# A list scheduler's table of lengths and distances renewed, and masked copies of VectorE written on two tensors

## The chip, the cores and the metric

The kernel runs on one core of a Trainium2 chip. The time is the device time of one execution in microseconds; the kernel before is given as the median of three runs, and one further execution was taken with the hardware profiler. Lower is better.

## What is computed

The input is `x` of 8 batches of 512 tokens by 256 features, in float32. A feed-forward block, an attention block and the same feed-forward block again are added to it one after the other:

```python
x = x + 0.5 * ffn(layernorm(x)); x = x + attn(layernorm(x)); x = x + 0.5 * ffn(layernorm(x))

def ffn(x):   # D = 256, 16 heads of 16, latent 64, 8 experts
    h = rmsnorm(x, gamma1)
    q = (h @ Wq + bq).reshape(b, t, 16, 16)
    k, v = split(((h @ Wdown + bdown) @ Wup + bup).reshape(b, t, 16, 32))
    att = softmax(einsum('bthd,btgd->bthg', q, k) / 4)     # among the 16 heads of one token
    x = x + einsum('bthg,btgd->bthd', att, v).reshape(b, t, 256) @ Wo + bo
    h2 = rmsnorm(x, gamma2)
    gate = softmax(h2 @ Wg + bg)
    return x + einsum('btd,edf,bte->btf', h2, We, gate)     # all 8 experts for every token

def attn(x):  # 8 heads of 32; the softmax runs over the heads, not over the keys
    scores = einsum('bngh,bmgh->bnmg', q, k) / 16
    return einsum('bnmg,bmgh->bngh', softmax(scores, axis=-1), v)
```

## The kernel before, in words

**Jobs.** The feed-forward block is run sixteen times: jobs 0 to 7 are the batches of the first pass, jobs 8 to 15 those of the second. A job has 512 tokens, in four tiles of 128 or two pairs of tiles. Each product is made of three products of rounded parts (`_hi` and `_lo`), six matmuls of 512 columns for most steps. Between the two passes stands the attention, 64 units of 256 queries by 128 keys, whose softmax over heads needs one pass of VectorE over all scores for the maximum (L1093), one for the sum (L1099), one of ScalarE for the exponential (L1288) and one of GpSimd for the division (L1463).

**Steps of a feed-forward job**, with the engine and the line: stats (VectorE, L914), norm (GpSimd, L1344 to L1351), xs (GpSimd, L1382), hT (TensorE transposes, L664), hT_hi and hT_lo (ScalarE L1146, VectorE L937), down (TensorE), la_hi, la_one, la_lo, q and kv (TensorE), q_turn and kv_turn (VectorE transposes, L952 and L964/L966), and then the small attention inside each token: **expand** writes keys and values into the tile `kvx`, four copies of each with all but one quarter of the rows masked to zero. Its eight masked copies are divided as "VPAAVPAV": three on VectorE (expand_V, L969), two on GpSimd (expand_P, L1390), three on ScalarE (expand_A, L1165). Then scores (TensorE, L613, 64 records of 64 columns), top (VectorE, L978 and L982), exp (ScalarE), turn_probs (TensorE), at (ScalarE, L1180), attend (TensorE, L624, 64 records of 68 columns), mult (VectorE, L992 and L994), turn_out (TensorE), out_turn (VectorE, L1003), oT, oT_hi, oT_lo (L1008), wo, x1 (VectorE, L1014), square, rms2, xs2, half (L1019), h2T, h2_hi, h2_lo (L1027), gate, gateT and gate_soft (L1046 to L1055). Last come 16 expert steps of six matmuls (L448), whose results alternate between VectorE (add, L1067) and ScalarE (y, L1238), and ysum on GpSimd. scores and attend are the two steps that use quarters of the array's columns; I call them the narrow steps.

**What sets the order.** `all_steps` lists every step with its engine, an assumed length in ns and the steps it follows. `all_orders` is a list scheduler: it plays the steps in time, each engine takes of what could start now the one with the highest rank (the longest way to the end of the program, plus 10000 for jobs 0, 1, 8 and 9), and the sequence that results is the order in which each engine's instructions are written. It also gives out the PSUM banks. On the chip no scheduler runs: each engine works its list from top to bottom and waits on semaphores. Between engines the planner assumes a fixed distance of 150 ns, and it holds one resource "port" for all of GpSimd's steps and for half, split_lo and expand_V of VectorE, so that in the plan these never overlap. The attention's steps are chained in a line fixed by `attention_plan`; only what stands between them is free.

**Weights.** They are loaded at the start, rounded by ScalarE (split_hi) and their rests subtracted by VectorE (split_lo, L886; for the biased matrix also L928 and L930) or GpSimd (rest_lo L1318, we_lo L1372, eight pieces of 1.26 us).

## Time and profile before

| | us |
|---|---|
| median of 3 runs (lowest, highest) | 1077.26 (1076.44, 1080.48) |
| the profiled execution | 1075.92 |
| its span, first to last instruction | 1073.8 |
| TensorE busy | 1008.5 (94%) |
| VectorE busy | 864.4 (80%) |
| GpSimd busy | 746.5 (70%) |
| ScalarE busy | 648.4 (60%) |

The time outside the span is 2.1 us. The first pass fills about 0 to 387 us, the attention 387 to 727, the second pass the rest, with some overlap at both seams. Busy times count an instruction from its start to its end, and matmuls overlap, so a stretch in which TensorE is busy all the time may still hold waits shorter than one matmul; for those the distances between starts are read.

### The profile page before, as it was taken

The page shows a single profiled execution, that of the slowest core. Times are in us where ns is not written, and L with a number is a line of the kernel's source. Part 1 is how long each engine was busy: PE and PEld are TensorE (multiplying, and loading weights), DVE is VectorE, ACT ScalarE, POOL GpSimd, SP SyncE. Part 2 cuts the span into 40 slices and gives each one's busy share as a digit, 9 for nine tenths or more (in the row PEclk, how much of TensorE's full clock was granted, in tenths as well). Part 3 has the DMA queues.
Part 4 walks back from the last instruction along what each step waited for, and adds up shares of the span by engine and source line. Part 5 has one row for each costly group of instructions (what it writes and reads, how often), then busy time and mean ns, then how long its engine had stood idle before and what let it go on. Part 6 is the DMA issues. An engine that isn't in the chain of part 4 may idle for free.

```text
span 1073.8 us, 28494 instructions
## 1 busy us (share of the span) xinstructions
PE 1008.5 (94%) x11320; PEld 782.7 (73%) x11320; DVE 864.4 (80%) x1356; ACT 648.4 (60%) x1347; POOL 746.5 (70%) x743
## 2 busy tenths in 40 slices
PE   4789999999999989999999999877999999999997
PEld 3577888788788776666666666456878788788785
DVE  7888788787877459999999999988877787786852
ACT  4565564565654447777777777557654555655642
POOL 7667476675763449889889889995865574664544
PEclk9899999999999999999999999999999999999999
DMA  6110000000000000000000000000000000000000
GB/s 201 63 49 2 2 2 1 3 1 2 2 2 1 1 2 1 2 2 2 2 2 2 2 2 2 2 2 2 2 21 2 22 4 19 22 1 22 22 1 40
DMA packets 8410, 14.29 MB, mean 13 GB/s; under 512 B 2516, under 2 KB 6102, under 8 KB 8280
## 3 DMA queue, kind: packets, MB, share of 16 engines
q1 hardware_dynamic: 8280, 12.47, 3.5%
q8 instruction: 92, 1.51, 0.6%
q14 instruction: 38, 0.31, 0.1%
HBM read 8.28 MB, written 4.19 MB: 12 GB/s over the span
## 4 chain that ended last, share of the span: by engine, by line
PE 81%; DVE 8%; issue 5%; POOL 3%; ACT 1%; POOLq 0%; DVEq 0%; ACTq 0%
PE psum L448 54%; PE psum L816 5%; PE psum L826 5%; PE psum L842 4%; PE psum L613 3%; PE psum L624 3%; DVE late L1099 3%; DVE oT L1093 2%; PE psum L727 1%; PE psum L742 1%; PE psum L718 1%; PE psum L708 1%; PE psum L664 1%; DVE hT L1085 1%; POOL kvx L1463 1%
## 5 line engine op out<-in xcount | busy, mean ns | idle before, releaser
L448 PE MATMUL psum<-we,h 128*128 128x512 f32 x1536 | 396.6, 402 | 0.3 <-DVE X L1067 0.3
L448 PEld LDWEIGHTS psum<-we,h 128*128 128x128 f32 x1536 | 275.9, 188 | 59.4 <-issue 2.4
L1238 ACT ACTIVATE late<-psum,gate 128x256 f32<-128x256 f32 x256 | 107.2, 471 | 140.9 <-PE psum L448 96.2
L1421 POOL TENSOR_TENSOR late<-late 128x512 f32<-128x512 f32 x64 | 82.5, 1289 | 147.8 <-ACT late L1238 147.8
L1067 DVE SCALAR_TENSOR_TENSOR X<-psum,gate,X 128x256 f32<-128x256 f32 x256 | 122.8, 480 | 60.3 <-PE psum L448 48.3
L1288 ACT ACTIVATE kvx<-psum 128x1024 f32<-128x1024 f32 x128 | 131.3, 1026 | 64.3 <-PE psum L826 64.1
L1093 DVE TENSOR_REDUCE oT<-psum 128x128 fp32r<-128x1024 f32 x128 | 154.6, 1220 | 16.5 <-PE psum L816 16.1
L1099 DVE TENSOR_REDUCE late<-kvx 128x256 f32<-128x2048 f32 x64 | 145.7, 2277 | 0.0
L1463 POOL TENSOR_TENSOR kvx<-kvx,late 128x2048 f32<-128x2048 f32 x32 | 125.7, 3928 | 20.7 <-ACT late L1295 20.7
L1463 POOL TENSOR_TENSOR late<-kvx,late 128x2048 f32<-128x2048 f32 x32 | 125.2, 3914 | 15.8 <-ACT late L1295 15.8
L826 PE MATMUL psum<-oT,neg_id 128*128 128x512 f32 x256 | 89.1, 429 | 15.2 <-DVE oT L1093 14.6
L1165 ACT ACTIVATE kvx<-kvcs,mask 128x512 f32<-128x512 f32 x96 | 63.5, 741 | 6.8 <-PE psum L624 3.4
L826 PEld LDWEIGHTS psum<-oT,neg_id 128*128 128x128 f32 x256 | 40.5, 188 | 31.4 <-DVE oT L1093 22.3
L969 DVE TENSOR_SCALAR kvx<-kvcs,mask 128x512 f32<-128x512 f32 x96 | 63.0, 710 | 0.2
L1390 POOL TENSOR_SCALAR kvx<-kvcs,mask 128x512 f32<-128x512 f32 x64 | 47.1, 750 | 17.9 <-PE psum L624 10.7
L1180 ACT ACTIVATE at<-psum 64x256 f32<-64x256 f32 x128 | 48.5, 379 | 14.6 <-PE psum L708 13.3
L816 PEld LDWEIGHTS psum<-late 32*128 32x128 f32 x1024 | 37.1, 187 | 27.3 <-issue 27.3
L816 PEld LDWEIGHTS psum<-kvcs 32*128 32x128 f32 x1024 | 36.7, 185 | 26.6 <-issue 23.9
L1426 POOL TENSOR_TENSOR X<-X,late 128x256 f32<-128x256 f32 x64 | 47.2, 737 | 9.5 <-DVE X L1067 0.4
L448 PEld LDWEIGHTS psum<-wq,hT 128*128 128x128 f32 x384 | 50.7, 192 | 2.5
L816 PE MATMUL psum<-kvcs 32*128 32x128 f32 x1024 | 49.3, 295 | 3.1 <-ACT kvx L1288 2.2
L448 PE MATMUL psum<-wq,hT 128*128 128x256 f32 x384 | 51.2, 283 | 0.0
(153 smaller groups left out, 2010.3 us busy)
## 6 DMA issues: line engine op xcount, KB each, us to landing
X<-in_L_attn_hidden_states SPq DMA_DIRECT2D x8, 512.0 KB, 5.8
out<-X SPq DMA_DIRECT2D x8, 512.0 KB, 2.7
X<-in_L_ffn_We SPq DMA_DIRECT2D x2, 1024.0 KB, 10.6
kvx<-in_L_ffn_Wq SPq DMA_DIRECT2D x1, 256.0 KB, 3.0
kvx<-in_L_ffn_Wup SPq DMA_DIRECT2D x2, 128.0 KB, 3.1
kvx<-in_L_ffn_Wo SPq DMA_DIRECT2D x1, 256.0 KB, 4.2
X<-in_L_attn_Wk SPq DMA_DIRECT2D x1, 256.0 KB, 2.9
X<-in_L_attn_Wq SPq DMA_DIRECT2D x1, 256.0 KB, 3.2
```

The source lines that it names most:

```text
L448: ins = e.matmul(out_ap, l, r, start=(n == 0 and not opened), stop=(n == len(terms) - 1), skip_group_check=opened)
L816: ins = e.matmul(psum[:, pair(half) + bank, n * HQN:(n + 1) * HQN], qk[b % 2][rows, 1, hg, m * P:(m + 1) * P], qk[b % 2][rows, 0, hg, q0:q ...
L826: ins = e.matmul(psum[:, bank, :].rearrange("p (g n) -> p g n", n=HQN), neg_id[:, :], mr[g // 2 % 2][:, queries(g)].unsqueeze(1).to_broadc ...
L969: expand(e, k, "V", lambda o, src, m_: e.tensor_scalar(o, src, m_, None, ALU.mult))
L1067: e.scalar_tensor_tensor(out=xi, in0=psum[:, u % 3, w * D:(w + 1) * D], scalar=gate[k % 2][:, i, 2 * n + w:2 * n + w + 1], in1=xi, op0=ALU ...
L1093: e.tensor_reduce(mr[g // 2 % 2][:, queries(g)], heads(g), AX.X, ALU.max).then_inc(a_max, 1)
L1099: e.tensor_reduce(rec[u % 2][:, :], a_ex[u % EXR][:, :, :], AX.X, ALU.add).then_inc(a_total, 1)
L1165: expand(e, k, "A", lambda o, src, m_: e.activation(o, src, ACT.Copy, scale=m_))
L1238: e.activation(y[:, n // 2 * 2 + w, :], psum[:, u % 3, w * D:(w + 1) * D], ACT.Copy, scale=gate[k % 2][:, i, 2 * n + w:2 * n + w + 1]).the ...
L1288: e.activation(a_ex[u % EXR][:, queries(g), :], heads(g), ACT.Exp, scale=float(D) ** -0.5).then_inc(a_exp, 1)
L1421: own.step(e.tensor_tensor(y[:, 0:2, :], y[:, 0:2, :], y[:, 2:4, :], ALU.add))
L1463: e.tensor_tensor(prob[u % 2][:, :, :].rearrange("p g n -> p n g"), a_ex[u % EXR][:, :, :], rec[u % 2][:, :].unsqueeze(2).to_broadcast([P, ...
```

## The change

The first part renews the numbers of the planner. Nearly all lengths get new values (expand_V from 1900 to 1750, expand_P from 1600 to 1450, expand_A from 2150 to 1880, xs2 from 2000 to 1600, norm from 2400 to 2730, and so on); no step is added or removed and no dependency changed. The one distance of 150 ns becomes a table by pair of engines. The port is dropped. A change between narrow and other steps on TensorE gets a price, and narrow steps that can follow each other are preferred. A table of constants by kind of step is added to the rank. Cut to its core:

```diff
-        put("DVE", 1800, ("stats", s), ...
-        put("POOL", 2400, ("norm", s), ("stats", s))
+        put("DVE", 1730, ("stats", s), ...
+        put("POOL", 2730, ("norm", s), ("stats", s))
...
-            for w, engine, ns in (("V", "DVE", 1900), ("P", "POOL", 1600), ("A", "ACT", 2150)):
+            for w, engine, ns in (("V", "DVE", 1750), ("P", "POOL", 1450), ("A", "ACT", 1880)):
...
+LAG = {"PE": {"ACT": 260, "DVE": 255, "POOL": 300}, "ACT": {"DVE": 140, "PE": 250, "POOL": 180},
+       "DVE": {"ACT": 120, "PE": 140, "POOL": 205}, "POOL": {"ACT": 75, "DVE": 75, "PE": 185, "SP": 0}, "SP": {}}
+NARROW = ("scores", "attend")
+SOONER = {"h2_lo": 35200, "add": 24800, "h2T": 20800, "gateT": 17300, "gate_copy": 10500, "wo": 3200, "down": 2100, "x1": 800,
+          "gate_exp": -200, "ysum": -1100, "q": -1600, "xs": -2200, "turn_probs": -3200, "kv_turn": -3600, "expand_A": -5600,
+          "scores": -5700, "mult": -23000}
+FIRST = {0: 10000, 7: 10000}
+SAME = 8000
...
-        if job in (0, 1, B, B + 1):
-            rank[p] += 10000
+        rank[p] += SOONER.get(p[0], 0) + FIRST.get(job % B if job >= 0 else job, 0)
...
-    def port(p):
-        return steps[p][0] == "POOL" or p[0] in ("half", "split_lo", "expand_V")
-        start = max(ready[steps[p][0]][p], free[steps[p][0]], free["port"] if port(p) else 0)
+        start = max(ready[steps[p][0]][p], free[steps[p][0]])
+    def change(p):
+        narrow = p[0] in NARROW
+        return 0 if steps[p][0] != "PE" or narrow == state["narrow"] else 140 if narrow else 100
...
-        p = max((q for q in ready[engine] if possible(q) <= now), key=lambda q: rank[q])
+        suits = lambda q: SAME if engine == "PE" and state["narrow"] and q[0] in NARROW else 0
+        p = max((q for q in ready[engine] if possible(q) <= now), key=lambda q: rank[q] + suits(q))
...
-        end[p] = now + steps[p][1]
+        end[p] = now + steps[p][1] + change(p)
```

The second part changes three instructions of each pair of tiles, 96 in all. The mask is one column per quarter, repeated over the tile:

```diff
                 elif name == "expand_V":
-                    expand(e, k, "V", lambda o, src, m_: e.tensor_scalar(o, src, m_, None, ALU.mult))
+                    expand(e, k, "V", lambda o, src, m_: e.tensor_tensor(o, src, m_.unsqueeze(2).to_broadcast([P, NR, HD]), ALU.mult))
```

What this does to the order is shown at three places. First, TensorE in the middle of the first pass, at the start of the experts of job 3 or 4 (kvx and qc are the scores, we the experts, wg the gate, ct the gate's transpose, the late tiles transposes, kvx and at the attend step). Before:

```order
L448 MATMUL psum<-we,h 128x512 x6
L448 MATMUL psum<-h,wg 8x512 x6
L613 MATMUL psum<-kvx,qc 32x64 x32
L755 MATMUL psum<-ident,ct 128x8 x4
L664 MATMUL psum<-ident,xs 128x128 x4
L448 MATMUL psum<-we,h 128x512 x6
L708 MATMUL psum<-ident,late 128x128 x4
L448 MATMUL psum<-we,h 128x512 x6
```

After (its lines are 15 higher):

```order
L463 MATMUL psum<-we,h 128x512 x12
L463 MATMUL psum<-h,wg 8x512 x6
L463 MATMUL psum<-we,h 128x512 x12
L770 MATMUL psum<-ident,ct 128x8 x4
L628 MATMUL psum<-kvx,qc 32x64 x64
L463 MATMUL psum<-we,h 128x512 x18
L723 MATMUL psum<-ident,late 128x128 x4
```

The two scores steps of a job, one before the first expert and one between gate and gateT, now stand one behind the other. Over the whole program the 64 narrow steps stood in 64 separate groups, and now stand in 49.

Second, VectorE at the very start, from the first statistics on (wd, wq and wu are weights' rests, hT, la, qc and kvcs the first steps of job 0). Before:

```order
L886 TENSOR_TENSOR wq<-kvx,wq 128x512
L914 BN_STATS bn_raw<-X 128x6 x4
L918 BN_AGGR mv<-bn_raw 128x2 x4
L937 SCALAR_TENSOR_TENSOR hT<-psum,gam,hT 128x256 x4
L928 TENSOR_SCALAR h<-h,row 2x512
L930 TENSOR_TENSOR wu<-kvx,h 2x512
L886 TENSOR_TENSOR wu<-kvx,wu 64x512
L944 SCALAR_TENSOR_TENSOR la<-psum,bdn,la 64x256
L952 STREAM_TRANSPOSE qc<-psum 128x16x32
L944 SCALAR_TENSOR_TENSOR la<-psum,bdn,la 64x256
```

After:

```order
L901 TENSOR_TENSOR wq<-kvx,wq 128x512
L943 TENSOR_SCALAR h<-h,row 2x512
L945 TENSOR_TENSOR wu<-kvx,h 2x512
L901 TENSOR_TENSOR wu<-kvx,wu 64x512
L929 BN_STATS bn_raw<-X 128x6 x4
L933 BN_AGGR mv<-bn_raw 128x2 x4
L952 SCALAR_TENSOR_TENSOR hT<-psum,gam,hT 128x256 x4
L959 SCALAR_TENSOR_TENSOR la<-psum,bdn,la 64x256
L967 STREAM_TRANSPOSE qc<-psum 128x16x32
L979 STREAM_TRANSPOSE kvcs<-psum 128x16x32
L981 STREAM_TRANSPOSE kvcs<-psum 128x16x32
L984 TENSOR_TENSOR kvx<-kvcs,mask 128x32x16 x3
```

The three instructions for the weight wu have moved ahead of the statistics of job 1 and of the first hT, and the first expand_V ahead of the second half of job 0. A little later on the same engine stood (top, mult, the expand_V of pair 2, out_turn):

```order
L992 RECIPROCAL rc<-psum 128x32
L994 TENSOR_TENSOR late<-psum,rc 128x512
L969 TENSOR_SCALAR kvx<-kvcs,mask 128x32x16 x3
L1003 STREAM_TRANSPOSE late<-psum 128x16x2x16
L964 STREAM_TRANSPOSE kvcs<-psum 128x16x32
L966 STREAM_TRANSPOSE kvcs<-psum 128x16x32
L1008 TENSOR_TENSOR oT<-psum,oT 128x2x256
```

and now stands:

```order
L1007 RECIPROCAL rc<-psum 128x32
L1009 TENSOR_TENSOR late<-psum,rc 128x512
L959 SCALAR_TENSOR_TENSOR la<-psum,bdn,la 64x512
L967 STREAM_TRANSPOSE qc<-psum 128x16x32
L1018 STREAM_TRANSPOSE late<-psum 128x16x2x16
L979 STREAM_TRANSPOSE kvcs<-psum 128x16x32
L981 STREAM_TRANSPOSE kvcs<-psum 128x16x32
L1023 TENSOR_TENSOR oT<-psum,oT 128x2x256
L984 TENSOR_TENSOR kvx<-kvcs,mask 128x32x16 x3
```

The out_turn of pair 0 no longer stands behind the expand_V of pair 2 but ahead of it, and so does oT_lo.

Third, VectorE at the seam from the attention to the second pass (L1093 and L1099 are the attention's maxima and sums). Before:

```order
L952 STREAM_TRANSPOSE qc<-psum 128x16x32
L914 BN_STATS bn_raw<-X 128x6 x4
L918 BN_AGGR mv<-bn_raw 128x2 x4
L964 STREAM_TRANSPOSE kvcs<-psum 128x16x32
L966 STREAM_TRANSPOSE kvcs<-psum 128x16x32
L937 SCALAR_TENSOR_TENSOR hT<-psum,gam,hT 128x256 x2
L1099 TENSOR_REDUCE late<-kvx 128x256
L944 SCALAR_TENSOR_TENSOR la<-psum,bdn,la 64x256
L952 STREAM_TRANSPOSE qc<-psum 128x16x32
L969 TENSOR_SCALAR kvx<-kvcs,mask 128x32x16 x3
```

After:

```order
L967 STREAM_TRANSPOSE qc<-psum 128x16x32
L1108 TENSOR_REDUCE oT<-psum 128x128
L979 STREAM_TRANSPOSE kvcs<-psum 128x16x32
L981 STREAM_TRANSPOSE kvcs<-psum 128x16x32
L1108 TENSOR_REDUCE oT<-psum 128x128
L952 SCALAR_TENSOR_TENSOR hT<-psum,gam,hT 128x256 x2
L1114 TENSOR_REDUCE late<-kvx 128x256 x2
L959 SCALAR_TENSOR_TENSOR la<-psum,bdn,la 64x256
L967 STREAM_TRANSPOSE qc<-psum 128x16x32
L929 BN_STATS bn_raw<-X 128x6 x4
L933 BN_AGGR mv<-bn_raw 128x2 x4
L984 TENSOR_TENSOR kvx<-kvcs,mask 128x32x16 x3
```

Job 8's transposes now stand between the last maxima of the attention, the two last sums follow each other, and the statistics of job 9 come after them.

## Rows read from the trace of the kernel before

**Rows 1.** The page's first part: busy us, share of the span and instructions by engine.

```profile
PE 1008.5 (94%) x11320; PEld 782.7 (73%) x11320; DVE 864.4 (80%) x1356; ACT 648.4 (60%) x1347; POOL 746.5 (70%) x743
```

**Rows 2.** Busy us of each engine by stretch, then granted clock, DMA share, GB/s.

```profile
20.00:50.00 30.00, 19.03 (x334) 15.53 (x332) 27.99 (x32) 17.52 (x30) 23.82 (x31) 0.86 0.18 57
...
200.00:250.00 50.00, 50.00 (x622) 40.95 (x621) 40.74 (x92) 27.97 (x68) 32.49 (x47) 1.00 0.01 2
...
450.00:500.00 50.00, 48.38 (x609) 33.78 (x608) 47.14 (x34) 38.31 (x61) 45.10 (x16) 1.00 0.01 2
...
700.00:750.00 50.00, 38.09 (x702) 29.00 (x694) 42.93 (x67) 31.36 (x63) 37.66 (x42) 1.00 0.01 2
```

**Rows 3.** Timeline of TensorE, first pass and end: start us, us, line, operation.

```profile
189.19 1.10 PE L613 MATMUL psum<-kvx,qc 128*32 128x64 f32 x64
190.22 1.65 PE L448 MATMUL psum<-we,h 128*128 128x512 f32 x6
191.71 1.54 PE L448 MATMUL psum<-h,wg 128*8 128x512 f32 x6
193.18 1.10 PE L613 MATMUL psum<-kvx,qc 128*32 128x64 f32 x64
...
1059.69 7.16 PE L448 MATMUL psum<-we,h 128*128 128x512 f32 x30
```

**Rows 4.** Timeline of TensorE in the opening; in brackets idle before, and its releaser.

```profile
48.10 1.93 PE L613 MATMUL psum<-kvx,qc 128*32 128x64 f32 x64 [5.97 <-issue]
...
65.34 0.96 PE L448 MATMUL psum<-we,h 128*128 128x512 f32 x3
```

**Rows 5.** Timeline of VectorE (first two) and GpSimd in the opening.

```profile
31.52 0.69 DVE L978 TENSOR_REDUCE mx<-psum 128x32 f32<-128x512 f32 x1 [0.94 <-PE psum L613]
...
40.34 7.54 DVE L969 TENSOR_SCALAR kvx<-kvcs,mask 128x512 f32<-128x512 f32 x3
...
39.88 1.40 POOL L1390 TENSOR_SCALAR kvx<-kvcs,mask 128x512 f32<-128x512 f32 x2
...
41.89 4.92 POOL L1372 TENSOR_TENSOR we<-X,we 128x512 fp32r<-128x512 f32 x4
```

**Rows 6.** Single lines L969 and L1055 (ns min/median/max), and three rows of the timeline.

```profile
L969 DVE TENSOR_SCALAR kvx<-kvcs,mask x96: 466/486/6749, 27.0 to 1011.3; 128x512 f32<-128x512 f32 x96
...
L1055 DVE TENSOR_TENSOR gate<-gl,gs x18: 175/194/418, 68.3 to 1047.0; 128x32 f32<-128x32 f32 x14, 128x16 f32<-128x16 f32 x4
...
7.59 0.69 DVE L886 TENSOR_TENSOR wq<-kvx,wq 128x512 fp32r<-128x512 f32 x1 [0.96 <-ACT wq L1107]
...
153.62 1.09 POOL L1401 TENSOR_SCALAR late<-X,rs,negm 128x256 f32<-128x256 f32 x2
...
154.33 0.41 DVE L1055 TENSOR_TENSOR gate<-gl,gs 128x32 f32<-128x32 f32 x1
```

**Rows 7.** Timeline of GpSimd (first) and VectorE at the start of job 0.

```profile
9.39 2.18 POOL L1382 TENSOR_SCALAR xs<-X,rs,negm 128x256 f32<-128x256 f32 x4
...
12.85 1.68 DVE L937 SCALAR_TENSOR_TENSOR hT<-psum,gam,hT 128x256 fp32r<-128x256 f32 x4
...
14.56 1.04 DVE L928 TENSOR_SCALAR h<-h,row 2x512 fp32r<-2x512 f32 x1
...
16.35 0.78 DVE L886 TENSOR_TENSOR wu<-kvx,wu 64x512 fp32r<-64x512 f32 x1
```

**Rows 8.** Timeline at the second seam: TensorE, VectorE twice, GpSimd, TensorE.

```profile
719.70 1.10 PE L613 MATMUL psum<-kvx,qc 128*32 128x64 f32 x64
...
727.68 0.69 DVE L978 TENSOR_REDUCE mx<-psum 128x32 f32<-128x512 f32 x1
...
751.81 0.69 DVE L1014 TENSOR_TENSOR late<-psum,late 128x512 f32<-128x512 f32 x1
...
720.41 3.91 POOL L1463 TENSOR_TENSOR late<-kvx,late 128x2048 f32<-128x2048 f32 x1
...
753.03 1.64 PE L448 MATMUL psum<-we,h 128*128 128x512 f32 x6
```

145 lines of the change are left out of this document (73 added, 72 removed).

## The prediction, made before the change was run

> **What bounds the kernel now.** I read the page's busy times first [rows 1]: TensorE is busy 94% of the span, the others 60 to 80%. The busy times by stretch say where it is not [rows 2]: in 200 to 250 us TensorE is busy all 50 us and VectorE 40.7, in 20 to 50 us VectorE 28.0 of 30 and TensorE 19.0, in 700 to 750 VectorE 42.9 and TensorE 38.1. So the two passes in their middle are bound by TensorE, whose work is fixed but for what it pays between steps, and the opening and the second seam by how soon VectorE feeds the first job. In the attention TensorE (48.4 of 50), VectorE (47.1) and GpSimd (45.1) are all near full and their order is chained, so a planner's numbers do nothing there. Next the distances between starts on TensorE [rows 3], since a busy engine can hide short waits: five experts without a break take 1.40 us each (29 distances between 30 matmuls in 7.16 less the last one's 0.4). In the middle of the pass every distance that I find is at its kind's least, so no step waits there for data. Last the timeline of the opening and of the second seam [rows 4, 5, 7, 8].
>
> **Part 1: fewer changes to narrow steps.** The price of a narrow step is more than its work. scores starts at 189.19 and is followed at 190.22; its 64 records, 1.10 us with a last one of some 0.22, begin within 0.88, so the next step begins 0.15 late. The expert behind it takes 1.49 to the next start instead of 1.40, and the gate step ahead of the other scores, which is six matmuls of 512 columns like an expert, 1.47, so at least 0.07 is paid on entering [rows 3]. Together 0.07 + 0.15 + 0.09 = 0.31 for a group; between two narrow steps that stand together something of it stays (a record begins 0.014 after the last on average, but I allow 0.15). I take 0.24, between 0.16 and 0.31. With 49 groups for 64 it is 15 times 0.24 = 3.6 us (2.4 to 4.7). All of it counts where TensorE is the bound, and most of the groups that went are there, one in each job. The other TensorE steps are the same in number and in price.
>
> **Part 2: does the middle stay fed?** The new order puts both scores of a job right behind gateT. Their last input is the expand of the second pair, and from the end of that pair's kv step to the second scores TensorE has, in the new order, five experts and gate, 8.4 us by 1.40 each, the other scores (1.03) [rows 3], and q, four transposes and gateT, which I estimate at 3.6: some 13 us. VectorE's average load in 13 us is 10.6 [rows 2], and of its steps there only kv_turn, two h2_lo, one add, q_turn and expand_V stand ahead of the scores. I cost this at nothing; the cover is the 9.3 idle us of VectorE in 50 [rows 2].
>
> **Part 3: masked copies on two tensors.** An undisturbed expand_V copy takes 0.47 to 0.49 us, and the nearest tensor_tensor of 512 columns with both inputs in SBUF 0.69 [rows 6]. So each of the 96 becomes 0.2 longer, 20 us of VectorE in all, mostly where it has room; in the opening and at the seam, where it has none, three to nine copies lie in each path, 0.7 to 1.9 us. Does the new form get free of GpSimd? The old form does not: 7.54 us went for three copies at 40.34, while GpSimd worked from 39.88 to 46.81 without a pause [rows 5], 6.2 more than three undisturbed copies. The nearest rows for two SBUF inputs and a repeated second one are L1055: 0.18 to 0.19 mostly, but 0.41 when a GpSimd copy runs from 153.62 to 154.71 beneath it [rows 6]. So the second input waits too. This agrees with the Trainium skill, page "SBUF — State Buffer", section "Who interferes with whom": a VectorE instruction with two SBUF inputs contends with a GpSimd instruction that reads SBUF, though not with one that only writes it, and the second to issue blocks fully. By that rule dropping the port from the plan is wrong, and what it would cost is a rival below. What rows don't show is whether a copy of the new form is passed over by a whole run of GpSimd instructions, as the old was. I take half of that loss.
>
> **Part 4: the opening.** Two things move against each other.
> The three instructions for wu, planned at 720 ns, take from 14.56 to 17.13 in the trace, and the new order has them ahead of the first hT_lo [rows 7]. The last of them has two SBUF inputs and GpSimd's xs copies run until 11.6 [rows 7], so I expect them to end near 12.7, statistics after them until 14.4, and the first hT_lo at 14.5 and not 12.85: 1.7 us late. What they delayed before (la_lo) then is not late any more, so the first kv_turn comes some 1.3 later, and not 1.7. Against this, the first scores no longer waits for six copies in a row but for three: the first top comes at about 29.5 (27.5 to 31) instead of 31.52.
> From there to the first expert, 65.34 before, it is 33.8 us, and VectorE's list fills it. The new list has one expand_V (1.3) and one hT_lo (0.8) more and a top (1.4) and a mult (some 1.0) less before it, nine copies in it that are 0.2 longer (1.9), three TensorE steps fewer after it (1.1), and loses the 6.2 us block or half of it. That is 33.8 - 0.3 + 1.9 - 1.1 - 3.1 = 31.2, so the first expert at 60.7, or 57.6 without any block, 63.8 with all of it. 4.6 us earlier; but TensorE has then done some 2.5 us less of other work (one scores, 1.03, three transposes and gateT, an estimate), which comes later. **2.1 us gained**, between 1.0 lost and 5.2 gained.
>
> **Part 5: the second seam.** The top of job 8's first pair starts at 727.68, though its scores was done at 720.8, and the first expert at 753.03 [rows 8]. In the new order GpSimd has a 2.4 us x1_base and two short steps more ahead of the last divisions but one, and 5 us of norm and xs less ahead of the last one, which ended at 724.3. So the second pair's expand, and the top behind it, come about 3 us earlier, at 724.7. From there the list to h2_lo had five steps that are now later (two tops, a kv_turn, an expand_V and a mult, 7.1 us) and has four that stood elsewhere (two hT_lo, a q_turn, an x1, 3.2; both sums are estimates from single rows of the same lines), with 0.7 for longer copies: 25.3 becomes 22.1, so the first expert at about 746.8. Of the 6.2 us, 3.6 are TensorE work put off (one scores, one attend, three transposes). **2.6 us gained**, between 0 and 6. What is late next is the transposes' chain itself: the steps of a pair from top to expert are each waited for by the next.
>
> **Nothing elsewhere.** The first seam keeps TensorE full before and after. The last 7 us after the last matmul are the same y, ysum and store. The end of job 15 has 16 experts behind its gate in either order.
>
> **Sum.** 3.6 + 2.1 + 2.6 = 8.3 us from the profiled execution's 1075.92 is 1067.6; its span is 1073.8 and 2.1 lie around it. The three runs' median is 1.3 higher than that execution, so against the median I would say 1069.0. I predict 1068.
>
> **The rivals.**
> A. *The block stays whole.* With the port out of the plan, expand_V and GpSimd's weight rests meet in the opening as before (6.2 us, the rest of the rule above), and copies and GpSimd steps lengthen each other at the seam. Then the opening gives -1, the seam about 0 and only the narrow groups count: 1075.9 - 3.6 + 1 = 1073. For it: the rows of L1055 and the 7.54 us. Against: the new order has most of the steps that matter ahead of that expand_V, and a step of GpSimd that only writes (q_zero) stands in the run.
> B. *The middle starves.* This ends slower. VectorE needs 1.3 more us per job, and where it meets GpSimd's copies more, as L1055 took 0.41 for 0.19 [rows 6]. If the second pair's expand then ends after the last expert ahead of scores, TensorE waits in every job. It decides where the 13 us of Part 2 fall under what VectorE and GpSimd need together: GpSimd has there two xs, a ysum, expand_P and small steps, about 8.5 by its average load of 32.5 in 50 [rows 2]. A wait of 1.5 us in 12 jobs is 18, less the 8.3: 1086. For it: a table of ranks that holds add and h2_lo high and scores low; against: 9 us free in 50.
> C. *All of it comes.* No block for two inputs against a run, and the seam follows the chain alone: 4.7 + 5.2 + 6 = 15.9, so 1060.
>
> **How the numbers follow.** The forecast (1064 to 1071) has a chance of 0.52, A 0.20, B 0.11, C (under 1064) 0.17. 0.5% of the time, about what a measurement of this kernel can tell from no change, is 5.4 us. Faster by more (below 1071.9) is the forecast, C and a little of A: 0.71. Within 0.5% is most of A and the milder ends of B: 0.19. Slower 0.10. The range leaves out half of B and the far end of C: 1058 to 1076.
>
> **What would show it.** In the new profile TensorE's busy time by stretch should stay at 50 of 50 in the middle of both passes; a wait of TensorE for kvx there is B. The distance between the same step of two jobs in the middle of a pass should be 0.2 to 0.3 shorter. The first expert should start near 60.7, and the first of the second pass some 10 us sooner than 753. The first hT_lo later than 14 shows the misplaced wu. A single L984 copy of over 3 us between 35 and 50 us is A; the least of its kind should be 0.66 to 0.7, with maxima over 1.2 where GpSimd runs. I am wrong if the attention's length changes by more than 2 us, or if the new copies never stretch.

## The result, and the profile after

| | us |
|---|---|
| before, median of 4 runs on the same chip (lowest, highest) | 1078.87 (1076.44, 1083.43) |
| after, median of 4 runs (lowest, highest) | 1100.16 (1098.72, 1101.8) |
| ratio, 95% interval | 1.0193 (1.0153 to 1.0233) |
| span of the profiled execution, before and after | 1073.8 and 1097.3 |

The change makes the kernel 1.9% slower, some 21 us. I had forecast 1068, with 1058 to 1076 as the range: the time is outside it and on the other side of no change.

The first part of the page of after, which answers [rows 1]:

```profile
PE 1016.7 (93%) x11320; PEld 791.0 (72%) x11320; DVE 885.7 (81%) x1356; ACT 644.7 (59%) x1347; POOL 775.8 (71%) x743
```

VectorE has 21 us more work, as forecast. But GpSimd has 29 us more, and no instruction of GpSimd was added or changed. Busy times by stretch (TensorE, its weight loads, VectorE, ScalarE, GpSimd; then granted clock, DMA share, GB/s), to be laid beside [rows 2]:

```profile
20.00:50.00 30.00, 22.09 (x353) 18.10 (x351) 26.73 (x31) 19.22 (x32) 23.46 (x31) 0.89 0.13 41
200.00:250.00 50.00, 48.84 (x526) 39.77 (x516) 41.55 (x86) 26.40 (x65) 35.41 (x47) 1.00 0.01 2
450.00:500.00 50.00, 48.39 (x609) 33.39 (x601) 46.77 (x32) 38.19 (x61) 44.95 (x16) 1.00 0.01 2
700.00:750.00 50.00, 39.04 (x562) 27.84 (x561) 39.44 (x47) 27.64 (x49) 43.47 (x35) 0.83 0.01 2
```

The attention is nearly the same (316.9 us from its first scores matmul to its last, for 314.8; the 2.1 is just over the 2 that I had named as a sign of being wrong). The middle of the pass is not: TensorE was busy 50.00 of 50 us and now waits 1.2 of them. The list of what TensorE waited for in after names who is late (us in total, times, longest):

```profile
PE psum L679 <- POOL xs L1397: 16.9, 6, 11.7
...
PE psum L628 <- POOL qc L1403: 10.8, 9, 1.8
PE psum L628 <- DVE kvx L984: 5.2, 1, 5.2
```

Of the first row 11.7 us are the start of the program, which before had too; two of its six waits, 1.7 us each, are new and come below. The second row is new: nine times a scores step (L628) waited for q_zero, GpSimd's MEMSET of qc. That list of before has no row of scores for GpSimd.

To see where the 23.5 us lie I took the start of the first expert step of each job from the two timelines:

| start of | before | after | later by |
|---|---|---|---|
| first expert of job 0 | 65.34 | 65.78 | 0.4 |
| of job 2 | 147.31 | 151.23 | 3.9 |
| of job 3 | 190.22 | 195.34 | 5.1 |
| of job 5 | 276.03 | 286.36 | 10.3 |
| last expert of pass 1 | 381.11 | 392.28 | 11.2 |
| first expert of job 8 | 753.03 | 764.68 | 11.6 |
| of job 10 | 835.64 | 854.09 | 18.5 |
| of job 13 | 964.54 | 989.70 | 25.2 |
| last expert of pass 2 | 1065.29 | 1088.79 | 23.5 |

The opening and the second seam, where I had expected 2.1 and 2.6 us of gain, give nothing, and each pass loses 11 to 12 us, nearly all of it by the first expert of job 5 or 13. A job in the middle takes 44.1 us and took 42.9. (By the stretch of a job I mean the time from its first expert to that of the next job; the scores, expands and xs that stand in it belong to the jobs behind.) The two scores steps in the stretch of job 4 in after, on TensorE:

```profile
241.28 1.10 PE L628 MATMUL psum<-kvx,qc 128*32 128x64 f32 x64
243.54 1.10 PE L628 MATMUL psum<-kvx,qc 128*32 128x64 f32 x64 [1.16 <-POOL qc L1403]
```

and what GpSimd did until then (xs, x1_base in two rows, expand_P, q_zero), with VectorE's copies of that time as the last row:

```profile
236.58 1.10 POOL L1397 TENSOR_SCALAR xs<-X,rs,negm 128x256 f32<-128x256 f32 x2
237.66 2.56 POOL L1416 TENSOR_SCALAR late<-X,rs,negm 128x256 f32<-128x256 f32 x2
240.31 1.28 POOL L1422 TENSOR_TENSOR late<-late,b_out 128x512 f32<-128x512 f32 x1
241.57 1.41 POOL L1405 TENSOR_SCALAR kvx<-kvcs,mask 128x512 f32<-128x512 f32 x2
242.92 0.52 POOL L1403 MEMSET qc<- 64x512 f32 x1
...
237.84 2.12 DVE L984 TENSOR_TENSOR kvx<-kvcs,mask 128x512 f32<-128x512 f32 x3
```

GpSimd works without a pause. Two things make it late: x1_base, 3.8 us here, stands ahead of expand_P and q_zero, and its two copies (L1416), which take 1.1 us together when nothing is beside them, take 2.56 while VectorE's three copies run. VectorE's own part is in time: its copies end at 239.96, ahead of both scores.

Forty microseconds later the same stretch has a second wait, 1.67 us, for an xs that was held in the same way (TensorE, GpSimd, VectorE):

```profile
284.50 0.63 PE L679 MATMUL psum<-ident,xs 128*128 128x128 f32 x4 [1.67 <-POOL xs L1397]
...
281.79 2.57 POOL L1397 TENSOR_SCALAR xs<-X,rs,negm 128x256 f32<-128x256 f32 x2
...
281.35 2.21 DVE L984 TENSOR_TENSOR kvx<-kvcs,mask 128x512 f32<-128x512 f32 x3
```

The stretch of job 12 has the same wait (1.70). Over the whole trace the longest L1416 copy says the same (ns, least/median/longest):

```profile
L1416 POOL TENSOR_SCALAR late<-X,rs,negm x64: 542/555/2061, 13.8 to 1033.3; 128x256 f32<-128x256 f32 x64
```

Its answer of before, line L1401, with the old form beside it:

```profile
L1401 POOL TENSOR_SCALAR late<-X,rs,negm x64: 542/554/946, 12.8 to 1005.7; 128x256 f32<-128x256 f32 x64
```

### The profile page after: what moved, and what is told of

Same layout as the page of the kernel before. It is cut to its first block and busy times, and to the rows that moved or that the text cites. A ratio compares the mean times of both kernels' runs of the same rounds, so it can differ in the third digit from the quotient of the medians.

```text
span 1097.3 us, 28494 instructions
## 1 busy us (share of the span) xinstructions
PE 1016.7 (93%) x11320; PEld 791.0 (72%) x11320; DVE 885.7 (81%) x1356; ACT 644.7 (59%) x1347; POOL 775.8 (71%) x743
## 5 line engine op out<-in xcount | busy, mean ns | idle before, releaser
L463 PE MATMUL psum<-we,h 128*128 128x512 f32 x1536 | 391.4, 401 | 0.0
L463 PEld LDWEIGHTS psum<-we,h 128*128 128x128 f32 x1536 | 279.4, 189 | 59.5 <-issue 0.3
L1253 ACT ACTIVATE late<-psum,gate 128x256 f32<-128x256 f32 x256 | 106.3, 468 | 157.4 <-POOL X L1441 94.3
L984 DVE TENSOR_TENSOR kvx<-kvcs,mask 128x512 f32<-128x512 f32 x96 | 76.2, 846 | 3.8 <-POOL late L1478 2.1
L1405 POOL TENSOR_SCALAR kvx<-kvcs,mask 128x512 f32<-128x512 f32 x64 | 54.7, 866 | 18.2 <-DVE kvcs L981 17.9
L1210 ACT ACTIVATE late<-late 128x256 f32<-128x256 f32 x64 | 26.1, 411 | 58.7 <-DVE late L1029 58.6
L628 PE MATMUL psum<-kvx,qc 128*32 128x64 f32 x2048 | 38.6, 232 | 22.1 <-POOL qc L1403 10.8
L1195 ACT ACTIVATE at<-psum 64x256 f32<-64x256 f32 x128 | 48.3, 377 | 11.9 <-PE psum L723 10.8
```

Source lines behind the costliest of these rows:

```text
L463: ins = e.matmul(out_ap, l, r, start=(n == 0 and not opened), stop=(n == len(terms) - 1), skip_group_check=opened)
L984: expand(e, k, "V", lambda o, src, m_: e.tensor_tensor(o, src, m_.unsqueeze(2).to_broadcast([P, NR, HD]), ALU.mult))
L1253: e.activation(y[:, n // 2 * 2 + w, :], psum[:, u % 3, w * D:(w + 1) * D], ACT.Copy, scale=gate[k % 2][:, i, 2 * n + w:2 * n + w + 1]).the ...
L1405: expand(e, k, "P", lambda o, src, m_: e.tensor_scalar(o, src, m_, 1.0, ALU.mult, ALU.mult))
```

## The experiments

Two theories stood at the start: that the form of the copies holds GpSimd back (T1), and that the new order is too tight whatever the form (T2). After the first runs came a third, that both cost and add up. Each ratio is to the kernel before, timed beside it on the same chip. "Old form" is VectorE's copy with one tensor and a number per row, "new form" the one on two tensors.

| kernel | median us | ratio (95% interval) |
|---|---|---|
| new order, old form (e1) | 1087.35 | 1.0086 (1.0060 to 1.0111) |
| old order, new form (e2) | 1085.04 | 1.0046 (1.0019 to 1.0073) |
| port back, new form (e3) | 1090.12 | 1.0101 (1.0058 to 1.0144) |
| new order, one copy of three (e4) | 1090.85 | 1.0111 (1.0065 to 1.0157) |
| port back, old form (e5) | 1079.13 | 0.9996 (0.9979 to 1.0013) |
| x1_base behind q_zero, new form (e6) | 1098.65 | 1.0162 (1.0135 to 1.0188) |
| port back, no constants, old form (e7) | 1086.48 | 1.0059 (1.0032 to 1.0086) |
| x1_base behind q_zero, old form (e8) | 1088.02 | 1.0065 (1.0040 to 1.0091) |
| x1_base behind q_zero and ysum, new form (e9) | 1091.18 | 1.0106 (1.0073 to 1.0138) |
| new, old, new form (e10) | 1088.35 | 1.0085 (1.0051 to 1.0118) |
| port back, old form, no preference (e11) | 1079.25 | 0.9993 (0.9973 to 1.0013) |
| x1_base behind both, old form (e12) | 1082.80 | 1.0025 (1.0003 to 1.0048) |
| old order, new form in the middle (e13) | 1083.24 | 1.0025 (0.9997 to 1.0053) |
| port back, constants early, old form (e14) | 1089.68 | 1.0085 (1.0055 to 1.0115) |

### The form and the port (e1, e2, e3, e5)

e1 is the changed kernel with this edit:

```diff
-                    expand(e, k, "V", lambda o, src, m_: e.tensor_tensor(o, src, m_.unsqueeze(2).to_broadcast([P, NR, HD]), ALU.mult))
+                    expand(e, k, "V", lambda o, src, m_: e.tensor_scalar(o, src, m_, None, ALU.mult))
```

> The changed kernel with its new order, but with VectorE's three masked copies of each pair in the old form (one tensor and one number per row). Theory T1 (the loss is in GpSimd's steps, which VectorE's longer copies hold back, and then in the second scores of each job, which waits for GpSimd's q_zero or expand_P): some 20 us of VectorE's work and the lengthened GpSimd steps go, the scores waits shrink from 1.1 us to under 0.5, and the time is 1085 to 1088. Rival T2 (the order alone is too tight, the form doesn't matter): 1098 to 1101 and the waits stay. If the old form is passed over by GpSimd more than the new one, it could even be slower than 1100.

e2 is the reverse edit in the kernel before.

> The kernel before with its old order and numbers, VectorE's masked copies alone in the new form on two tensors. T1: 96 copies longer by 0.2 us, in an order that keeps GpSimd apart from them in the plan, so TensorE's middle stays fed: 1079 to 1085. T2: the form is neutral, 1077 with 3 to either side. Above 1090 the form would carry most of the loss in any order.

e3 is the changed kernel with the port back in its planner:

```diff
-    free = dict.fromkeys(engines, 0)
+    free = dict.fromkeys((*engines, "port"), 0)
...
+    def port(p):
+        return steps[p][0] == "POOL" or p[0] in ("half", "split_lo", "expand_V")
     def possible(p):
-        start = max(ready[steps[p][0]][p], free[steps[p][0]])
+        start = max(ready[steps[p][0]][p], free[steps[p][0]], free["port"] if port(p) else 0)
...
+        if port(p):
+            free["port"] = end[p]
```

> The changed kernel, new form kept, with the planner's port put back for all of GpSimd's steps and for half, split_lo and expand_V of VectorE (50 narrow groups where the changed kernel has 49). T1: GpSimd's steps and the copies stand apart again, the scores waits go, 1075 to 1085. T2: ranks and constants set the tightness, not the port: 1095 or more.

e5 has both edits.

> The changed kernel with both of the parts undone that touch the shared side: the planner's port is back and VectorE's masked copies are in the old form; the new lengths, distances, constants and the narrow preference stay (50 narrow groups). From the first four runs: the old form alone took 13 us off, the port alone 10 us, and one of VectorE's copies in place of three left 10 us of loss. Theory T3 (two separate losses: the form costs 0.2 us a copy at seams and in the opening, and without the port GpSimd's x1_base of 2.4 us stands ahead of the second expand_P of most jobs, so that q_zero and the second scores come late): both go, 1074 to 1080. Rival T4 (constants and the pairing of scores leave the chain from scores to attend too tight in any case): 1083 to 1088.

Measured, as four corners and two: with the old form 1079.1 with the port and 1087.4 without it; with the new form 1090.1 and 1100.2; in the old order 1079.7 and 1085.0. So dropping the port costs 8 us with the old form and 10 with the new, the form costs 13 us without the port, 11 with it and 5 in the old order. The runs of the four corners are not all of one chip, and by the ratios it is 10 and 10 us for the port, 12 and 11 for the form, each ratio good to 2 to 5 us: the two costs add up, and a difference between the corners is not shown. T1 and T2 each name about half (e3 fell between the ranges of both), and the two together are the whole loss: e5 is level with the kernel before. Everything else of the change (lengths, distances, narrow price and preference, constants) comes out at zero in sum, though not each for itself, as e7 will show.

Where the costs lie can be read from the starts of the first experts. The three middle jobs of each pass, together:

| kernel | jobs 2 to 4 | jobs 10 to 12 |
|---|---|---|
| before | 128.7 | 128.9 |
| port back, old form (e5) | 129.8 | 129.5 |
| port back, new form (e3) | 129.9 | 130.0 |
| new order, old form (e1) | 133.1 | 132.8 |
| after | 135.1 | 135.6 |
| x1_base behind q_zero, new form (e6) | 135.2 | 135.6 |
| x1_base behind both, new form (e9) | 134.0 | 133.1 |
| x1_base behind both, old form (e12) | 131.8 | 131.1 |

Dropping the port costs each middle 3 to 6 us. The form costs them 2.0 and 2.8 us without the port and 0.1 and 0.4 with it; with the port its cost lies in the opening (the first expert at 64.89 in e3, 59.56 in e5) and between the last expert of pass 1 and the first of job 10 (4.9 us). The wait for xs in the stretch of job 4 tells the form apart: 1.67 us in after, 1.10 in e10 (below), 0.42 in e1.

What the form does can be read where e5 and e3 have the same order. GpSimd's two xs copies and VectorE's three masked copies in e5, old form:

```profile
23.99 1.59 POOL L1402 TENSOR_SCALAR xs<-X,rs,negm 128x256 f32<-128x256 f32 x2
...
23.98 2.06 DVE L989 TENSOR_SCALAR kvx<-kvcs,mask 128x512 f32<-128x512 f32 x3
```

and in e3, new form:

```profile
24.46 2.65 POOL L1402 TENSOR_SCALAR xs<-X,rs,negm 128x256 f32<-128x256 f32 x2
...
24.42 1.89 DVE L989 TENSOR_TENSOR kvx<-kvcs,mask 128x512 f32<-128x512 f32 x3
```

In the old form the engines take turns: GpSimd's 1.1 us become 1.59, VectorE's 1.4 become 2.06. In the new form VectorE's three run through undisturbed (three times 0.68, less the overlap of their ends) and GpSimd waits for all of them. I summed, over all GpSimd instructions that overlap such a copy and take at least 0.15 us more than the lower fifth of their line, what they take above that: 7.6 us in before, 8.4 in e1, 9.2 in e5, and none over 0.7 each; 25.0 in e2, 29.1 in e3, 30.9 in after, with 9 to 13 of more than 1 us each in a trace.

### One copy in place of three (e4)

```diff
-                if owner == who:
+                if owner == who and (who != "V" or n == 0 or c % (2 * B) < 2):
```

> The changed kernel with one of VectorE's three masked copies of each pair left out but the first (two of the three are not made, for all but the first two pairs of each pass), so the output is not the reference's; order and everything else as in the changed kernel. This takes 1.3 to 2 us of VectorE off each pair and most of what GpSimd is held back by. T1: the scores waits are gone in the middle, 1078 or less. T2 as a wait for ScalarE or GpSimd's own lateness: the waits stay, 1090 or more.

1090.85. The rival's number: with two of VectorE's three copies gone TensorE's middle still waits. It waits elsewhere, though: at attend behind both hT, 0.6 to 0.7 us in three jobs of a pass, at turn_probs, and inside the second scores, where no engine is named (more of this below); no longer ahead of the second scores for GpSimd. That was the hint that freeing one step uncovers another wait on the same chain. And the one copy that e4 leaves pair 2 in the opening stands alone in its row: one instruction that waits beside a run of GpSimd, 6 us for 0.7.

```profile
46.19 5.98 DVE L984 TENSOR_TENSOR kvx<-kvcs,mask 128x512 f32<-128x512 f32 x1
```

### What stands ahead of q_zero and of ysum on GpSimd (e6, e8, e9, e12)

e6 adds an edge to the changed kernel's plan, e9 adds two; e8 and e12 are the same with the old form:

```diff
-            put("POOL", 2420, ("x1_base", s, p), ("norm", s), ...
+            put("POOL", 2420, ("x1_base", s, p), ("q_zero", s, 1), ("norm", s), ...                      # e6, e8
+            put("POOL", 2420, ("x1_base", s, p), ("q_zero", s, 1), ("ysum", s - 2, 3), ("norm", s), ...  # e9, e12
```

TensorE's order in the middle stays word for word. GpSimd's list behind the third ysum of job 2 becomes:

```
before  ysum 2 2, q_zero, xs, expand_P 9, q_zero, x1_base, ysum 2 3, x1_base
after   ysum 2 2, xs, x1_base, expand_P 9, q_zero, xs, ysum 2 3, x1_base
e6      ysum 2 2, xs, xs, expand_P 9, q_zero, x1_base, ysum 2 3, x1_base
e9      ysum 2 2, xs, xs, expand_P 9, q_zero, ysum 2 3, x1_base, x1_base
e5      ysum 2 2, expand_P 9, q_zero, ysum 2 3, xs, x1_base, xs
```

> The changed kernel, new form, no port, with one more edge in the plan: a job's x1_base steps may start only after the q_zero of its second pair. TensorE's order is unchanged in the middle; on GpSimd x1_base of jobs 2 to 5 and 10 to 13 moves from ahead of the second expand_P to behind q_zero. T3: the waits of scores 5, 7, 9, 11 and 21 to 27, which are 1.0 to 1.5 us each and 10 us together, go: 1089 to 1093. If the chain behind takes over what scores gives up (as attend waits 0.7 us a job in the run with the old form), half of it: 1094 to 1097. Rival (GpSimd is late because VectorE's copies stretch it, wherever x1_base stands): 1098 to 1101.

> Old form, no port, and the edge that keeps x1_base behind q_zero. The kernel with the old form alone took 1087. There scores no longer waits in the middle, but attend 0.7 us in each job and now and then turn_probs. If x1_base is behind those waits too: 1079 to 1082. If they come from the chain of scores, top, exp, turn_probs and at, which now has fewer experts of TensorE beside it: 1085 to 1088.

e6 took 1098.65, the rival's number, and e8 1088.02, no better than e1. But the trace of e6 does not bear the rival out. The second scores in the stretches of jobs 2 to 4 no longer wait for GpSimd. In the stretch of job 2, and of jobs 10 to 12, the wait is three experts further on. TensorE in that of job 2:

```profile
153.12 2.01 PE L628 MATMUL psum<-kvx,qc 128*32 128x64 f32 x128
155.06 4.46 PE L463 MATMUL psum<-we,h 128*128 128x512 f32 x18
160.83 0.63 PE L723 MATMUL psum<-ident,late 128*128 128x128 f32 x4 [1.31 <-ACT late L1184]
```

turn_probs waits for exp (L1184). ScalarE, and GpSimd's ysum of that time:

```profile
159.33 0.84 ACT L1253 ACTIVATE late<-psum,gate 128x256 f32<-128x256 f32 x2 [5.35 <-POOL X L1441]
160.06 1.15 ACT L1184 ACTIVATE late<-late 128x512 f32<-128x512 f32 x2
...
156.31 1.29 POOL L1436 TENSOR_TENSOR late<-late 128x512 f32<-128x512 f32 x1
157.68 0.73 POOL L1438 TENSOR_TENSOR late<-late 128x256 f32<-128x256 f32 x1
158.56 0.74 POOL L1441 TENSOR_TENSOR X<-X,late 128x256 f32<-128x256 f32 x1
```

VectorE had finished top of the first pair at 157.45. But on ScalarE exp stands behind a y (L1253), and this y waits 5.35 us for the last ysum of the job before, which GpSimd ends at 159.3. In after the same y waits 5.34 us for it, so that the wait of the scores had been hiding this one. In the kernel before x1_base stands ahead of that ysum too (it ends 6.3 us behind the job's first expert, 8.0 in e6), but there exp stands ahead of gate_exp and nothing urgent is behind that y. Hence the second edge:

> The changed kernel, new form, no port, with two edges in the plan: a job's x1_base steps start only after the q_zero of its second pair and after the last ysum of the job whose experts run then. On GpSimd both now stand ahead of x1_base; TensorE's order in the middle is the same. With the first edge alone the scores waits went, but turn_probs waited 1.3 to 1.5 us instead: exp stands behind a y on ScalarE, and that y waits for the last ysum. Theory T5 (a chain of GpSimd: ysum, y, exp, turn_probs beside q_zero, scores): with both out of the way the period of a job falls from 44.1 to 42.7 to 43.2, 8 jobs, so 1088 to 1092. Rival (VectorE's own list sets the period): 1097 to 1101.

> Old form, no port, and both edges of the run with ysum ahead of x1_base. The same without edges took 1087.4, with the first edge 1088.0; there attend waits 0.7 us and turn_probs and an expert now and then. T5: 1079 to 1083, the period of a job near 42.8. If what is left in the old form is the chain of scores, top, exp, turn_probs and at itself: 1086 to 1088.

e9 took 1091.18 and e12 1082.80, both inside what this theory gave. In e9 the same ysum ends at 155.0, the y waits 2.95 us instead of 5.35, and turn_probs follows its experts without a gap:

```profile
155.03 0.84 ACT L1253 ACTIVATE late<-psum,gate 128x256 f32<-128x256 f32 x2 [2.95 <-POOL X L1441]
...
153.17 4.46 PE L463 MATMUL psum<-we,h 128*128 128x512 f32 x18
157.47 0.60 PE L723 MATMUL psum<-ident,late 128*128 128x128 f32 x4
```

The period was less clean than expected: jobs 2 and 3 take 44.11 and 44.11 us in after, 43.31 and 44.14 in e9, 44.32 and 43.58 in e1, 42.99 and 43.66 in e12, and 42.91 and 42.90 in before. The job behind them loses 2 to 4 us in all four. In e1, e9 and e12 two things account for half to two thirds of this. One is the wait for xs shown above: 1.77 us in e9, 0.44 in e12. The other is a pause inside the second scores step, with no releaser in the profile. Job 3 has one too; in e9:

```profile
194.53 1.67 PE L628 MATMUL psum<-kvx,qc 128*32 128x64 f32 x99
197.42 0.64 PE L628 MATMUL psum<-kvx,qc 128*32 128x64 f32 x29 [1.23 <-issue]
```

Without their pauses (1.23 and 0.77) job 3 takes 42.9 us in e9 and in e12, what it takes in before. Ten of the kernels have such pauses, always after 94 to 125 narrow matmuls in a row, and the same few matmuls are hit from kernel to kernel: 0.9 us in sum in after, 0.8 in e5, 3.1 in e1, 3.6 in e9, 4.0 in e12. In before, e2, e7, e11, e13 and e14, where fewer narrow steps stand together, none is over 0.1 us. Each of them ends 1.2 to 1.5 us after a 16 KB packet of the program itself (queue q8, kind instruction) has landed, so I take it that TensorE had run out of instructions there; no run was made to test this.

So the two edges together are worth 9 us of 1100 with the new form and 5 with the old, and the first alone 1.5 or nothing. That is not the price of x1_base's place in the middle: of the 7.3 us between the traces of after and e9 3.7 lie in the six middle jobs (table above) and 3.2 between the passes, where the planner's order moved with the edges and the granted clock differs too. The port is worth 5.2 and 5.6 us in the same middle jobs. In its order both xs stand behind expand_P, q_zero and ysum as well (the row of e5 above), which no run here takes apart.

### The run, or the length of a copy (e10)

```diff
+                    ones = iter(("new", "old", "new"))
+                    expand(e, k, "V", lambda o, src, m_: e.tensor_tensor(o, src, m_.unsqueeze(2).to_broadcast([P, NR, HD]), ALU.mult)
+                           if next(ones) == "new" else e.tensor_scalar(o, src, m_, None, ALU.mult))
```

> The changed kernel with its order, and of VectorE's three masked copies of a pair the first and the last in the new form, the middle one in the old. From the traces so far: beside copies of the old form GpSimd's steps are lengthened by at most 0.45 us each and 8 to 10 us in all, beside the new form by up to 1.5 us each and 25 to 34 us in all, as if GpSimd waited for the whole run of three. If the length of the run does the harm, one copy of the old form in between lets GpSimd in: no GpSimd step longer by more than 1 us, some 15 us in all, and the time near that of the old form, 1087 to 1091. If the harm is the 0.2 us that each new copy takes more, two thirds of the 13 us between the forms stay: 1094 to 1098.

1088.35. Two thirds of the longer copies are still there and 12 of the 13 us between the forms are gone. The xs copies of e10 (first row) and of after (second):

```profile
L1399 POOL TENSOR_SCALAR xs<-X,rs,negm x64: 542/558/1235, 9.7 to 975.0; 128x256 f32<-128x256 f32 x64
```

```profile
L1397 POOL TENSOR_SCALAR xs<-X,rs,negm x64: 540/554/2034, 9.9 to 987.1; 128x256 f32<-128x256 f32 x64
```

The longest is 1.24 us in place of 2.03: 0.68 above the median, the length of one new copy, where it was 1.48, the rest of a run of three. In sum GpSimd's instructions are lengthened by 22.3 us, more than the 15 that I had expected, so it is not the sum that counts but the single long wait on the chain: the waits for q_zero fall from 10.8 us to 5.7. That the run does most of the harm, and not the 0.2 us a copy, is shown for this order.

### The pairing, the constants, the middle (e7, e11, e13, e14)

e7 is e5 with `SOONER = {}` and the old 10000 for the first two jobs of a pass. e14 is e5 with the constants given to those two jobs alone:

```diff
-        rank[p] += SOONER.get(p[0], 0) + FIRST.get(job % B if job >= 0 else job, 0)
+        first = job in (0, 1, B, B + 1)
+        rank[p] += (SOONER.get(p[0], 0) if first else 0) + (10000 if first else 0)
```

> Old form, port back, and the constants by kind of step taken out (the 10000 for the first two jobs of a pass is back as before), so that of the change the new lengths, the distances by pair of engines and the price and preference of narrow steps stay: 57 narrow groups. The two scores of a job stand apart again, each far behind its expand. If the constants and the pairing cost the rest, 1072 to 1079; if the lengths and distances themselves make a tight plan, 1083 or more.

> Old form, port back, new lengths and distances, and the constants by kind of step only for the first two jobs of each pass (with 10000 added to those jobs as before). With the constants for all jobs it took 1079.1 (first expert 59.6), without any 1086.5 (first expert 72.0). If the constants do their good in the opening and their harm in the middle: first expert by 61, jobs of 43.1, 1073 to 1078. If the gain in the opening comes from the missing 10000 of job 1 and not from the constants: first expert 65 or later, 1080 to 1085.

Both are slower than e5, by 7 and 11 us, first for the opening: the first expert starts at 71.96 and 73.23, against 59.56 in e5 and 65.34 before. 7 us of this are left at the end of pass 1 in both; the rest, 2 us in e7 and 6 in e14, comes from there on. The middle of pass 1 is quiet in both, 43.1 to 43.2 us a job. e7 is 6 us slower than the kernel before, so the new lengths and distances with the pairing cost that much, and the constants, with the changed places of the 10000, give it back. The time of e14 lies outside both ranges given for it: the constants on the first jobs alone don't bring the earlier first expert. What e5 has and e14 has not is the 10000 on the first and last job of a pass, against the first two, and constants for the jobs behind; which of them it is stays open.

e11 is e5 with `SAME = 0`.

> Old form, port back, and the preference for a narrow step behind a narrow step set to nothing (the price stays): 59 narrow groups in place of 50; the two scores of a job stand three experts apart. The same kernel with the preference took 1079.1. By the price of a group in the prediction, 0.24 us, this costs 2.2 us: 1081 to 1082. But the second scores waits up to 0.9 us in some jobs of the kernel with the preference, and those waits should go: then 1077 to 1080.

1079.25 against 1079.13: no difference, with each ratio good to 2 us. Nine groups more, and the pauses inside the second scores gone.

e13 is the kernel before with the new form for pairs 4 to 11 of each pass.

```diff
-                    expand(e, k, "V", lambda o, src, m_: e.tensor_scalar(o, src, m_, None, ALU.mult))
+                    expand(e, k, "V", (lambda o, src, m_: e.tensor_tensor(o, src, m_.unsqueeze(2).to_broadcast([P, NR, HD]), ALU.mult)) if 4 <= k % (2 * B) < 12 else
+                           (lambda o, src, m_: e.tensor_scalar(o, src, m_, None, ALU.mult)))
```

> The kernel before with its order, and VectorE's masked copies in the new form only for pairs 4 to 11 of each pass, in the old form elsewhere. With the new form everywhere this order took 1085.0, 5 us more than before: in that trace the first expert comes 2.6 us later, the second pass's first expert 5.9 later, but each job in the middle takes 42.66 us and not 42.90. If the harm is all where VectorE is the bound (opening and seam), this gives 1076 to 1079, the same or 1 to 2 us less than before. If the longer copies and the held GpSimd cost in the middle too: 1081 to 1084.

The time doesn't decide (1.0025, from 0.9997 to 1.0053), the trace does for the middle: the first experts of jobs 2 to 5 start at 147.28, 189.93, 232.59 and 275.24, 42.65 us apart, where before had 42.90. So in the old order the new form costs nothing in the middle, and 2.6 of the 5 us of e2 lie in its opening (first expert 67.90; 65.34 in before, 65.28 in e13). The rest would lie at the second seam, where e2 has its first expert at 758.91 for 753.03, 3.3 us more than the opening gave. But e13, with the old form there, has it at 760.59, so the traces don't lay that on the form. The row of e13 for 700 to 730 us shows what else differs: a granted clock of 0.77, where before had 1.00.

```profile
700.00:730.00 30.00, 21.31 (x207) 15.94 (x200) 21.35 (x28) 11.96 (x24) 22.71 (x22) 0.77 0.00 1
```

What the form costs at that seam in the old order stays open. The 0.25 us that a middle job gains in e2 and e13 is for the most part a wait of TensorE behind the second hT (0.57 to the next start in before, 0.35 in e2 and e13); why the longer copies take it away I did not find.

## Why the prediction was wrong, point by point

**Part 1, fewer narrow groups: right in size for one group, not seen in the time, and with a cost left out.** In e5 the job from 144.83 to 187.65 takes 42.82 us with one wait of 0.33 behind the second hT, in before 42.90 with one of 0.22. Without these, 42.49 against 42.68: 0.19 for the one group that a job has less, where I took 0.24. (That 0.22 stands in each middle job of before, so my reading that every distance there is at its kind's least was wrong.) In the time it isn't to be seen: nine groups at 0.19 are 1.7 us, and e5 and e11 agree within 0.1, each good to 2. What I left out is the pause inside long rows of narrow matmuls, 0.8 us in e5 and 3 to 4 in e1, e9 and e12, as much as the 15 groups give.

**Part 2, the middle stays fed at no cost: the step that failed.** I named the input that comes last, the second pair's expand, and then counted VectorE's steps and its idle time in 50 us. GpSimd's list I never read in its order, though I had it: x1_base is ahead of the second expand_P and q_zero there, and ysum behind them. Its mean load of 32.5 in 50 hid that the steps that matter come at the end of a row of 8 us without a pause. The wait that I put at nothing is 0.8 to 1.5 us in eight jobs. The second miss is the one behind: with the two scores moved, exp moved too, to a place behind a y of the new job, and so the last ysum of the old job came on TensorE's path. Price: 8 to 10 us for the dropped port (e5 to e1, e3 to after), of which the place of x1_base is a part; what else of GpSimd's new order costs, the place of xs above all, stays open. Rival B named the place, with a chance of 0.11 and 1.5 us in 12 jobs, but made VectorE's expand the late one, and it was GpSimd's. Nor did my range fit its chances: B's 1086 lies wholly above 1076, not half of it.

**Part 3, the copies: right on VectorE, missing on GpSimd.** Least and median 675 and 685 ns, as forecast (0.66 to 0.7), and 21 us more work. The row of L1055 had told me that the new form contends. In the sum I then asked only what VectorE would suffer (rival A had GpSimd's steps lengthened, but at the seam alone). The term that was missing is the other side: GpSimd waits for a whole run of three such copies, 1.5 us at a time. The form costs 5 us in the old order, 11 to 13 in the new. The Trainium skill, page "SBUF — State Buffer", section "Who interferes with whom", says that the first to issue has the shared pair for the whole instruction and the other blocks fully. For the old form the trace of before agrees: no GpSimd copy is lengthened by more than about one masked copy (946 less 554 ns). For the new form they differ: 2061 less 555 is more than two copies of 0.69.

**The block of the opening: rival A, whole.** I took half of 6.2 us. The first of the three copies took 5.98 us in after and 7.00 in e2, against 6.75 before and 5.73 in e1: either form is passed over by a whole run. Against A I had set a q_zero in the run, a step that only writes; but the block of before already had one (L1388, 41.22 to 41.73) and went on. In after:

```profile
46.87 7.18 DVE L984 TENSOR_TENSOR kvx<-kvcs,mask 128x512 f32<-128x512 f32 x3
...
47.17 1.28 POOL L1387 TENSOR_TENSOR we<-X,we 128x512 fp32r<-128x512 f32 x1
48.45 1.41 POOL L1405 TENSOR_SCALAR kvx<-kvcs,mask 128x512 f32<-128x512 f32 x2
49.82 2.47 POOL L1387 TENSOR_TENSOR we<-X,we 128x512 fp32r<-128x512 f32 x2
```

**Part 4, the opening.** The first expert came at 65.78, not 60.7; the first hT_lo at 13.72, for which I had said 14.5, since the wu steps were not held by xs and ended at 10.52, not 12.7; the first top at 31.06 (29.5). With the whole block my own sum gave 63.8. What the new form does beside that shows in one and the same order: it moves the first expert from 59.56 (e5) to 64.89 (e3). The direction was right for the order with the port, where e5 has it 5.8 us earlier than before, and little was left without it: 1.0 in e1. So was the warning that the work put off comes later: from the first expert of job 0 to that of job 2 e5 takes 85.27 us and before 81.97, 3.3 given back, where I had estimated 2.5.

**Part 5, the seam.** From the start of the attention's last scores (701.22 before, 714.45 after) to the first expert of pass 2 it is 51.8 us before and 50.2 after; 46.9 in e5 and 46.4 in e1. So 4.9 to 5.4 us come with the old form and 1.6 in after, for 6.2 forecast. Some of the difference is the clock (see the end), and the form alone does not settle it: e6 and e9, with the new form, have 46.8 and 46.9. And from there to job 10 e5 takes 5.2 us more than before, for 3.6 put off.

**The sum.** 8.3 of gain became 21 of loss. The gains of the order are there with the port and the old form, and cancel against what they put off: e5 wins 5.8 us in the opening and 3.6 between the passes and loses 5.3 in each pass (ratio 0.9996). And two terms are missing, 8 to 10 us for the dropped port, which is GpSimd's order in the main, and 11 to 13 for the form.

## What to carry to other kernels

Before a step is moved next to its consumer, write down the order of every engine that feeds it, not only the load of the busiest: a mean of 65% hides a row of 8 us without a pause, and what stands in it ahead of the wanted step is the price. A resource in a planner that looks like dead weight (here one "port" for two engines) may be what keeps urgent and long steps in the right order, so take it out alone and time it. When two groups of many short matmuls are joined, look inside the row for pauses that no engine explains. When an instruction gets a second SBUF input, price the other engine on the shared side, and if the form must stay, don't put several in a row.

## What the runs showed of the hardware

**Who waits depends on the form.** Beside VectorE copies with one tensor, GpSimd's instructions were at most 0.44 us longer (once 0.67, in e5, where a VectorE step with two SBUF inputs ran just ahead of the copies) and VectorE's copies were lengthened too; beside three in a row with two tensors GpSimd waited up to 1.6 us, and up to 0.69 where a one-tensor copy stood between. The other way round a VectorE copy of either form waited for a whole row of GpSimd instructions and took 5.7 to 7.0 us. In e4 such a copy, with two tensors, began at 46.19, 0.3 us ahead of GpSimd's next instruction that reads (46.50), and still ended only behind GpSimd's row, at 52.17.

**A long row of short matmuls can pause with no engine to blame.** After 94 to 125 narrow matmuls in a row TensorE stood still for 0.2 to 1.4 us in ten kernels, and went on 1.2 to 1.5 us after a packet of instructions had landed. The two went together in every case; that the one is the cause of the other is not tested.

**The granted clock at the seam differs from kernel to kernel and from run to run.** Of 730 to 750 us, in before and in after:

```profile
730.00:750.00 20.00, 15.12 (x386) 12.32 (x384) 17.32 (x28) 14.18 (x31) 8.67 (x13) 1.00 0.01 2
```

```profile
730.00:750.00 20.00, 15.55 (x308) 12.61 (x299) 9.66 (x16) 9.71 (x20) 14.96 (x18) 0.59 0.01 2
```

A mean of 0.59 is most of the stretch at 1.2 GHz, the lower of the clock's two levels (the other is 2.4). Just ahead of it and in it TensorE waited 2.39, 1.62 and 1.84 us for GpSimd, and a scores step takes 1.93 us there, for 1.10 elsewhere:

```profile
729.71 1.93 PE L628 MATMUL psum<-kvx,qc 128*32 128x64 f32 x64 [2.39 <-POOL kvx L891]
733.25 1.94 PE L857 MATMUL psum<-late 128*32 128x256 f32 x16 [1.62 <-POOL late L1478]
737.03 1.93 PE L628 MATMUL psum<-kvx,qc 128*32 128x64 f32 x64 [1.84 <-POOL qc L1403]
```

The kernel before itself took from 1075.1 to 1085.9 us over all its runs, at mean clocks from 0.993 to 0.983; the one execution that I had worked from stood at the fast end (1075.92, 0.991). A few us at a seam can't be told from this by one trace, so where e13 loses its time stays open.
